# A two-layer graph kernel: inputs laid out anew in memory, first-layer statistics and one activation reordered

## The edit

x reaches the chip with the 16 tiles of one partition side by side, so that a quarter is 2 KB in a row for each partition instead of four pieces of 512 bytes. adjT is stored by unit, so that a unit is 8 KB in a row for each partition in memory, and lies so on the chip too (`[P, C, T, CH]`), instead of four pieces of 2 KB. The host lays both out. The loads after the first wait for the first quarter of x only. The low part of quarter 0 is formed ahead of the statistics of quarter 2, ScalarE takes the quarters one after the other, and of quarter 0 VectorE normalises two tiles instead of one. On TensorE `second(0, 0)` stands ahead of `first(7)`. Later, `second_swish(2)` stands ahead of `turned(0)` and `turned(1)` on ScalarE. The row gather takes its indices from a new table of the plan, since a row's place has changed.

```diff
-    at_r = b.at("at_r", [P, T, N], b.at_off, FP32R)
+    at_r = b.at("at_r", [P, C, T, CH], b.at_off, FP32R)
+    by_dve = (2, 1, 1, 1)
-    x_d = x.rearrange("(t p) f -> p t f", p=P)
-    at_d = adjT.rearrange("(t p) n -> p t n", p=P)
+    x_d = x.rearrange("p (t f) -> p t f", f=F)
+    at_d = adjT.rearrange("(u p) (q j) -> u p q j", p=P, q=Q)
...
             def load(u):
                 c, a = divmod(u, Q)
-                cols = slice(c * CH, (c + 1) * CH)
-                pool.dma_start(at_r[:, part(a), cols], at_d[:, part(a), cols]).then_inc(s_unit[u], 16)
+                pool.dma_start(at_r[:, c, part(a)], at_d[u]).then_inc(s_unit[u], 16)
...
             load(0)
-            pool.wait_ge(s_x[1], 16)
-            load(1)
-            pool.wait_ge(s_x[2], 16)
-            for u in range(2, T):
+            pool.wait_ge(s_x[0], 16)
+            for u in range(1, T):
                 load(u)
...
             def first_norm(c):
                 scales(c, part(c))
-                t = (c + 1) * Q - 1
-                normalise(h0_sb[:, t, :], t).then_inc(s_norm0, 1)
+                for t in tiles(c)[-by_dve[c]:]:
+                    done = normalise(h0_sb[:, t, :], t)
+                done.then_inc(s_norm0, 1)
...
             first_statistics(0)
+            first_norm(0)
             first_statistics(1)
-            first_norm(0)
+            first_low(0)
+            first_norm(1)
             first_statistics(2)
-            first_norm(1)
-            first_low(0)
+            first_low(1)
+            first_norm(2)
             first_statistics(3)
-            first_norm(2)
-            first_low(1)
+            first_low(2)
             first_norm(3)
-            first_low(2)
             first_low(3)
...
             def first_features(c):
                 act.wait_ge(s_rstd, c + 1)
-                for t in tiles(c)[:-1]:
+                for t in tiles(c)[:-by_dve[c]]:
...
-            first_std(0)
-            first_std(1)
-            first_features(0)
-            first_std(2)
-            first_features(1)
-            first_std(3)
-            first_features(2)
-            first_features(3)
+            for c in range(C):
+                first_std(c)
+                first_features(c)
...
             act.preload_act_table_set("silu_and_others")
+            second_swish(2)
             turned(0)
             turned(1)
-            second_swish(2)
...
-                    rhs = at_r[:, t, c * CH:(c + 1) * CH]
+                    rhs = at_r[:, c, t, :]
...
             first(6)
+            second(0, 0)
             first(7)
-            second(0, 0)
             first_dense(1)
```

More of the change, by code:

```diff
@@ L37, in columns @@
     return [slice(a, e) for a, e in zip(starts, starts[1:])] + [starts[-1]]
-IOTA, KIDX, SEG, M1, M2, CAPS, LOW, LIFTS, BOUNDS, SLOTID, OFFC, PARTS, QUADS, PLAN = columns(
-    NS, 16, 48, BLOCKS, BLOCKS, 3, 1, 2, 4, BLOCKS + 1, 3, 4, 2)
+IOTA, KIDX, SEG, M1, M2, CAPS, LOW, LIFTS, BOUNDS, SLOTID, OFFC, PARTS, QUADS, KROW, PLAN = columns(
+    NS, 16, 48, BLOCKS, BLOCKS, 3, 1, 2, 4, BLOCKS + 1, 3, 4, 2, 16)
 class Chain:
@@ L120, in build_fast @@
     score_w, row_w = b.w1x_sb[:, F:F + 2], b.w1x_sb[:, F + 1:F + 2].to_broadcast([F, P])
-    at_r = b.at("at_r", [P, T, N], b.at_off, FP32R)
-    at_bf = at_r.bitcast(BF16).rearrange("p t (n two) -> p t n two", two=2)[:, :, :, 1]
+    at_r = b.at("at_r", [P, C, T, CH], b.at_off, FP32R)
+    at_bf = at_r.bitcast(BF16).rearrange("p c t (n two) -> p c t n two", two=2)[:, :, :, :, 1]
     lo0 = b.slot("lo0", [P, T, F], 1, dtype=FP32R)
@@ L415, in _ @@
             pool.tensor_tensor(pay_sb[:, 0, 0, :], key_sb[:, 0, :], key_sb[:, 1, :], ALU.add).then_inc(s_key, 1)
-            parts = adjT.rearrange("n (c m) -> (n c) m", c=C)
+            parts = adjT.rearrange("r (q j) -> (r q) j", q=Q)
             def gather_rows(c):
@@ L501, in test @@
                 c, a = divmod(u, Q)
-                tile = at_r.bitcast(FP32)[:, part(a), c * CH:(c + 1) * CH]
+                tile = at_r.bitcast(FP32)[:, c, part(a)]
                 dve.scalar_tensor_tensor(odd, tile, 0.5, tile, ALU.is_gt, ALU.not_equal,
@@ L536, in _ @@
             dve.wait_ge(s_later, 3 * 16)
-            for o in range(2):
-                dve.tensor_copy(pay_sb[:, o, 2, :], plan_sb[:, KIDX])
+            dve.tensor_copy(pay_sb[:, 0, 2, :], plan_sb[:, KIDX])
+            dve.tensor_copy(pay_sb[:, 1, 2, :], plan_sb[:, KROW])
             def residual(g):
@@ L630, in _ @@
             dve.sem_inc(s_resr, 1)
-            dve.scalar_tensor_tensor(indexr_sb[lead], resr_sb[lead, 1:2].to_broadcast([ROWS, C]), float(C),
+            dve.scalar_tensor_tensor(indexr_sb[lead], resr_sb[lead, 1:2].to_broadcast([ROWS, C]), 1.0,
                                      plan_sb[lead, PARTS], ALU.mult, ALU.add).then_inc(s_idxr, 1)
@@ L1010, in plain @@
                         mm = pe.matmul(bank(1)[c * SLOTS:(c + 1) * SLOTS, :], pq_bf[:, t, :],
-                                       at_bf[:, t, c * CH:(c + 1) * CH], start=(t == 0), stop=(t == T - 1))
+                                       at_bf[:, c, t], start=(t == 0), stop=(t == T - 1))
                 return mm
@@ L1175, in spread @@
                     pe.wait_ge(s_ylo, t + 1)
-                rhs = at_r[:, t, n * CH:(n + 1) * CH]
+                rhs = at_r[:, n, t, :]
                 pe.matmul(bank(4 + n), y_hi[:, t, :], rhs, start=(t == 0 and n >= 2), stop=False)
@@ L1275, in build_general @@
     s_dve = sem("s_dve_chain")
-    x_d = x.rearrange("(t p) f -> p t f", p=P)
-    at_d = adjT.rearrange("(t p) n -> p t n", p=P)
+    x_d = x.rearrange("p (t f) -> p t f", f=F)
+    at_d = adjT.rearrange("(c a p) (q j) -> c p a q j", c=C, p=P, q=T // C)
     def general_sync(sp, needed):
@@ L1283, in general_sync @@
             sp.dma_start(x_sb, x_d).then_inc(s_ld, 16)
-            for t in range(T):
-                sp.dma_start(at_sb[:, t, :], at_d[:, t, :]).then_inc(s_adj, 16)
+            for u in range(T):
+                c, a = divmod(u, T // C)
+                sp.dma_start(at_sb[:, a * (T // C):(a + 1) * (T // C), c * CH:(c + 1) * CH], at_d[c, :, a]).then_inc(s_adj, 16)
             for c in range(C):
@@ L1491, in build @@
 def build(nc, x, adjT, W0, b0, W1, W1T, a1, upper, pattern, plan, b0c, xT, rows, outT):
-    b = buffers(nc, *x.shape)
+    b = buffers(nc, *rows.shape)
     s_flag = nc.alloc_semaphore("s_general_decided")
@@ L1504 @@
     F = x.shape[1]
+    T = x.shape[0] // P
+    C, Q = x.shape[0] // CH, CH // P
     arrays = {
-        "x": x, "adjT": np.ascontiguousarray(adj.T), "W0": W0, "b0": b0.reshape(1, F), "W1": W1,
+        "x": np.ascontiguousarray(x.reshape(T, P, F).transpose(1, 0, 2)).reshape(P, T * F),
+        "adjT": np.ascontiguousarray(adj.T.reshape(C, Q, P, C, CH).transpose(3, 0, 2, 1, 4)).reshape(x.shape[0], -1),
+        "W0": W0, "b0": b0.reshape(1, F), "W1": W1,
         "W1T": np.ascontiguousarray(W1.T), "a1": np.ascontiguousarray(a1.reshape(2, F).T),
     }
-    T = x.shape[0] // P
     p = np.arange(P)[:, None]
@@ L1526 @@
             np.minimum(p[:, 0], 2)],
-        np.concatenate([slot, p], axis=1) + 1, one * np.array([[FIRST, OPEN, 0]]), one * (4 * BIG + np.arange(4)[None, :]),
+        np.concatenate([slot, p], axis=1) + 1, one * np.array([[FIRST, OPEN, 0]]), one * (4 * BIG + x.shape[0] * np.arange(C)[None, :]),
         s == np.arange(2)[None, :],
+        (np.arange(T)[None, :] // Q * P + p) * Q + np.arange(T)[None, :] % Q - 4 * BIG,
     ], axis=1).astype(np.float32)
```

## The computation

```python
# x: 2048 x 128 float32, adj: 2048 x 2048 of zeros and ones, W, W1: 128 x 128
h = relu(layernorm(x))
x1 = silu(adj @ h @ W + b)
x = x + silu(adj @ x1 @ W + b)
h = relu(layernorm(x))
XW = h @ W1
den = exp(leaky_relu(s_row[:, None] + s_col[None, :]))   # s_row, s_col = XW @ halves of a
att = den / (adj @ den)                                  # 0 where the divisor is 0
return x + adj @ (att @ XW)
```

## Baseline

| | before |
|---|---|
| median of 3 runs | 175.03 us (173.47 to 176.12) |
| the profiled execution | 174.9 us, span 173.1 us |
| PE busy | 146.2 us (84%) |
| DVE busy | 90.8 us (52%) |
| ACT busy | 63.4 us (37%) |
| POOL busy | 33.4 us (19%) |
| chain that ended last | PE 67%, DMA 17%, DVE 4%, issue 4%, ACT 3%, POOL 3% |
| loads of adjT | 16 of 1024.0 KB, median 20.4 us from issue to landing |
| loads of x | 4 of 256.0 KB, median 4.9 us from issue to landing |

### Profiler output for the unedited kernel

How to read it: one execution, slowest core, us unless ns; L and a number is a source line. 1 busy time by engine, 2 the same in 40 slices (tenths; PEclk the granted TensorE clock), 3 DMA queues, 4 the chain that set the end, 5 groups by cost and what they waited for, 6 DMA issues and landing times.

```text
span 173.1 us, 2281 instructions
## 1 busy us (share of the span) xinstructions
PE 146.2 (84%) x823; PEld 112.6 (65%) x823; DVE 90.8 (52%) x245; ACT 63.4 (37%) x120; POOL 33.4 (19%) x58
## 2 busy tenths in 40 slices
PE   0039979899999999996996678769997999999991
PEld 0037648678788788885873335346676888888880
DVE  1686994999999714540707276843358304020220
ACT  2559121111121112545637811872389505020011
POOL 4199700000001200002002262686000000000000
PEclk9999999999999999999999999978999999999999
DMA  5999999999994000000222040212100000000033
GB/s 160 267 380 388 388 375 390 386 390 382 387 341 142 0 4 0 0 0 2 61 61 60 13 114 4 63 42 59 38 0 0 0 4 0 0 0 0 0 127 127
DMA packets 15168, 22.30 MB, mean 129 GB/s; under 512 B 1051, under 2 KB 5820, under 8 KB 15154
## 3 DMA queue, kind: packets, MB, share of 16 engines
q0 software_dynamic: 9184, 17.94, 36.8%
q1 hardware_dynamic: 5970, 4.18, 8.4%
HBM read 20.15 MB, written 2.10 MB: 129 GB/s over the span
## 4 chain that ended last, share of the span: by engine, by line
PE 67%; DMA 17%; DVE 4%; issue 4%; ACT 3%; POOL 3%; SPq 1%; POOLq 0%; DVEq 0%; ACTq 0%
DMA at_r<-adjT 11%; PE psA L946 8%; PE psB L1177 8%; PE psA L945 8%; PE psB L1178 8%; PE psA L1168 6%; PE psB L914 5%; PE psB L915 5%; DMA x_sb<-x 4%; PE psB L1129 2%; POOL at_r L362 2%; DMA row_r<-adjT,indexr_sb 2%; PE psB L992 2%; PE psA L1003 2%; PE psA L1143 2%
## 5 line engine op out<-in xcount | busy, mean ns | idle before, releaser
L914 PE MATMUL psB<-at_r,hi 128*128 128x512 f32 x64 | 28.2, 440 | 13.3 <-DMA at_r<-adjT 13.2
L503 DVE SCALAR_TENSOR_TENSOR odd<-at_r 128x2048 bf16<-128x2048 f32 x16 | 36.6, 2290 | 1.3
L915 PE MATMUL psB<-at_r,lo 128*128 128x512 f32 x64 | 26.3, 411 | 0.0
L945 PE MATMUL psA<-at_r,hi 128*128 128x512 f32 x64 | 26.1, 408 | 0.0
L1177 PE MATMUL psB<-at_r,y_hi 128*128 128x512 f32 x64 | 25.2, 394 | 0.0
L946 PE MATMUL psA<-at_r,lo 128*128 128x512 f32 x64 | 25.0, 391 | 0.0
L914 PEld LDWEIGHTS psB<-at_r,hi 128*128 128x128 f32 x64 | 12.8, 201 | 18.6 <-DMA at_r<-adjT 15.6
L1178 PE MATMUL psB<-at_r,y_lo 128*128 128x512 f32 x64 | 24.9, 390 | 0.0
L1168 PEld LDWEIGHTS psA<-xw_sb,z_sb 128*128 128x128 f32 x96 | 13.0, 203 | 3.4 <-DVE y_lo L677 1.4
L915 PEld LDWEIGHTS psB<-at_r,lo 128*128 128x128 f32 x64 | 12.9, 201 | 3.0 <-issue 0.5
L1168 PE MATMUL psA<-xw_sb,z_sb 128*128 128x128 f32 x96 | 13.7, 290 | 1.3 <-DVE y_lo L677 0.9
(11 more groups left out here) (186 smaller groups left out, 196.6 us busy)
## 6 DMA issues: line engine op xcount, KB each, us to landing
at_r<-adjT POOLq DMA_DIRECT2D x16, 1024.0 KB, 20.4
x_sb<-x SPq DMA_DIRECT2D x4, 256.0 KB, 4.9
outT<-rt_sb SPq DMA_DIRECT2D x4, 256.0 KB, 2.7
rows<-xw_all SPq DMA_DIRECT2D x3, 256.0 KB, 2.3
rt_sb<-xT SPq DMA_DIRECT2D x1, 512.0 KB, 3.4
rows<-xw_all SPq DMA_DIRECT2D x2, 128.0 KB, 1.9
pattern_r<-pattern POOLq DMA_DIRECT2D x1, 256.0 KB, 3.1
plan_sb<-plan SPq DMA_DIRECT2D x1, 238.5 KB, 6.5
```

The lines of the kernel that those rows point to most:

```text
L503: dve.scalar_tensor_tensor(odd, tile, 0.5, tile, ALU.is_gt, ALU.not_equal, accum_out=b.odd_sb[:, u:u + 1]).then_inc(s_odd, 1)
L914: pe.matmul(bank(4 + c % 2), hi0[:, t, :], rhs, start=(t == 0), stop=False)
L915: mm = pe.matmul(bank(4 + c % 2), lo0[:, t, :], rhs, start=False, stop=(t == T - 1))
L945: pe.matmul(bank(c), hi1[:, t, :], rhs, start=(t == 0), stop=False)
```

## Forecast, written ahead of the run

The prediction took the loads of adjT to bound the kernel up to 31.69 us. It summed 3.0 us from the loads and 1.5 us from the swish to 4.5 us, giving 170.5 us, range 167.5 to 173.3.

## Timing with the edit

The edit cost 1.1% of the run time.

| | before | after |
|---|---|---|
| median of 20 runs | 175.01 us (173.47 to 176.96) | 177.47 us (175.02 to 181.21) |
| the profiled execution | 174.9 us, span 173.1 us | 178.78 us, span 176.9 us |
| PE busy | 146.2 us | 149.8 us |
| POOL busy | 33.4 us | 30.1 us |
| mean granted clock of TensorE in the profiled execution | 0.99 | 0.961 |

The kernel became slower by about 1%: the ratio is 1.011, with a 95% interval of 1.008 to 1.014. The ratio leaves out the slowest executions of either kernel (nine of the changed kernel, the profiled one among them; its other eleven have a median of 176.71 us), so it is a little nearer to one than the ratio of the medians, 1.014.

What follows compares the result with a forecast made beforehand.

Steps and rivals of the forecast that it cites:

- What bounds the kernel: Up to 31.69 us the loads of adjT bound the kernel; TensorE idles 13.2 us on them, 11.4 us before its first product.
- The strongest way to no gain: Large adjT pieces crowd out quarters 1 to 3 of x, or run at 360 GB/s, 3.4 us longer; about 174 us.
- The last unit: Unit 15 of adjT, arriving at about 53 us, close to when wanted; coming earlier sets the first half's gain, 3.0 us.
- the early issue: Loads of adjT issued from about 4 instead of 8.57 us, with larger pieces, fill most of the slow start: 2 us.
- a higher rate: Transfers of adjT: perhaps 1 us more from a slightly higher rate of the 8 KB pieces.
- start-up: First two transfer slices: of 3.9 us not moved at full rate, some 1.7 us is start-up that no order removes.
- The first product: TensorE starts at some 8.5 us instead of 11.38, worth only what the last unit allows.
- `second(0, 0)` ahead of `first(7)`: On TensorE, covers the last gap at adjT, before unit 7; worth only what the last unit allows.
- The swish: Chunk 2's swish ahead of the relu copies removes the 1.5 us the turn back waits for it, on TensorE's path.

## Review

### Why the prediction was wrong

The prediction was 170.5 us, with a range of 167.5 to 173.3 us; measured were 177.47 us. The main cause: the pieces of adjT, four times as large, held back five small constants that were in flight beside them. In the profiled execution the last of these, the 1 KB load of the attention vectors, landed 16 us after its issue, TensorE stood 3.5 us waiting for it, and then ran 5.9 us at the lower of its two clock levels. With those constants issued first by ScalarE and nothing else altered, the kernel took 170.58 us, 6.1 and 6.9 us less than the changed kernel's two medians of 176.71 and 177.47 us.

- **What bounds the kernel.** The prediction took the loads of adjT for the bound up to 31.7 us and looked for all waits there. The changed kernel waits for adjT only before its first product; its bound in this stretch is a load that had not shown up in any wait before. This is the step that failed: the other loads in flight, and the clock after a wait for them, were put at nothing without a reason. They cost 6.56 us by the dense product of chunk 1 (`first_dense(1)`), which started at 39.42 us, and at 32.86 us with the constants issued first.
- **The strongest way to no gain.** It named large pieces that crowd out quarters of x. The mechanism was right and the victim wrong: x landed by about 10 us, and behind it the constants took another 10.6 us. That is some 33 pieces per DMA engine at 0.32 us, the time that 8 KB take an engine at 415 GB/s; at 2 KB the same estimate gives 2.8 us. With pieces of 2 KB and all else as changed the wait did not arise, and the kernel took 174.88 us.
- **The last unit.** Predicted to come 3 us earlier, 2 us by the early issue and 1 us by a higher rate. The small load behind it landed at 50.6 us instead of 53.3 (issued at 12.04 us, 38.6 us to landing): 2.7 us. The sum was close by luck, for both terms were wrong. With the early issue and pieces of 2 KB that load landed at 54.4 us, so the early issue brought nothing by itself; with pieces of 8 KB and the old waits, which held the loads until 6.6 us, it landed at 51.1 us (13.85 and 37.2). So nearly all of the gain comes with the larger pieces, at 416 GB/s instead of 386 from 13 to 48 us. The 1.7 us that the prediction took off for start-up are shown by no run. TensorE came too late to use the gain: in the profiled execution of the changed kernel it began unit 15 at 57.62 us.
- **The first product** was put at 8.5 us; it came at 10.63 us instead of 11.38. The low part of the first quarter was ready at 8.3 us, but unit 0 was not. The gain here was 0.75 us, not 2.9. With the constants early it was no better (10.57 us), and at most some 0.7 us more could have come of it: TensorE then began unit 15 at 51.42 us, and the load behind that unit landed at 50.7 us (issued at 12.29 us, 38.4 us to landing).
- **`second(0, 0)` ahead of `first(7)`** was to cover the gap before unit 7. With the units arriving faster there was no gap to cover, and `first_dense(1)`, now straight behind `first(7)`, waits 0.73 us for the copy of that unit's result. A small loss that the prediction did not see.
- **The swish** was put at 1.5 us on the path to the end. The wait is gone, and with this edit alone the kernel before took 172.24 us, ratio 0.984 (0.974 to 0.994); the profile gives it about 1.5 us. Right.

So the sum of gains was about right, 4.5 us against the 4.6 us measured once the constants came in time, in part by luck. In the profiled executions 3.9 us of this are there at the end of the second propagation, 2.4 us from the loads and 1.5 us from the swish; the other 0.7 us come after it, where the kernel before spent 3.4 us at the lower clock and the one with early constants none. Missing was one cost: 3.5 us idle, and some 3.0 us for 5.91 us of products at half the clock, 6.5 us in all, near the 6.56 us at `first_dense(1)`.

That is the profiled execution of the changed kernel. Over its twenty executions the time falls as the mean clock rises, and a straight line through them comes to 174.3 us at a clock of 1.00, an estimate. By it some 3.7 us over 170.58 us are left without the clock, about the wait alone, and the other 3 us of the median go with the clock, the later stretch at the lower level included. One run does not fit: with the wait filled by added products, which kept the clock at 1.00 there, the median was 176.83 us, no less than the 176.71 us above. How much of the loss in an ordinary execution is the clock's stays open.

### What to carry to other kernels

Before making the pieces of a large transfer bigger, list every small load in flight beside it with the time at which its reader wants it. Here a small load paid about one large piece's time for each of its own pieces (an estimate, 0.32 us for each of some 33). Issue the small loads first, and larger pieces are a gain: 170.58 us with 8 KB and the constants issued first by ScalarE, against 174.88 us with 2 KB, where the constants came in time as they were. A new wait of TensorE can cost more than its length: 3.5 us of waiting went with 6.56 us at `first_dense(1)` in the profiled execution, because the clock fell in it. And test the terms of a sum one by one: a right total can hide two wrong terms, as with the last unit.

### What the runs showed of the hardware

- A load of 1 KB in 128 rows, the last of five small loads in its queue, landed 16.2 us after its issue beside pieces of 8 KB. With pieces of 2 KB it was there when TensorE came for it, 13 us after its issue (5.14 and 18.1 us). Its bytes did not tell its time; a count of pieces gave an estimate that fits.
- The same bytes moved at some 415 GB/s in pieces of 8 KB and at some 386 GB/s in pieces of 2 KB (386 and 416 GB/s from 13 to 48 us before and after).
- In the profiled execution of the changed kernel the granted clock fell to 0.50 when TensorE had been idle for about 2.7 of 3.5 us, and stayed there for 5.9 us of products. Gaps of 0.3 to 0.6 us in the kernel before were followed by no fall, and with the wait filled but for 1.1 us the clock stayed at 1.00. The Trainium skill, "TensorE: Matmul & The Clock Gate", "Part 1: The HAM clock gate", says that the engine falls to 1.2 GHz when idle and returns to 2.4 GHz with activity; the windows agree, with 0.50 and 1.00 as the only steady levels. One stretch does not: the first products, from 10.63 to 16.3 us, also start 0.43 us apart, but their granted clock reads 1.00.
- A second stretch at the lower clock, at 112 to 123 us or earlier (92 to 97 us with pieces of 2 KB), comes and goes between executions in a stage of many short waits: in the profiled executions about 3.4 us of it in the kernel before, about 6.8 us in the kernel after and with the wait filled, none with the constants issued first. What decides on it was not tried; it goes with part of the spread of the times.
